# The attention mask as a TensorE product, and six weight chunks split by GpSimd during attention

**Trace summary.** The page is one execution under the profiler, slowest core; times in us unless marked ns, Lnnn a source line. Parts: engine busy times, 40 slices in busy tenths (PEclk is TensorE's granted clock), DMA queues, the critical chain, the costliest instruction groups (busy, mean ns, idle before and its releaser), DMA issues.

```text
span 353.8 us, 5845 instructions
## 1 busy us (share of the span) xinstructions
PE 294.7 (83%) x1757; PEld 189.2 (53%) x1757; DVE 213.6 (60%) x481; ACT 148.5 (42%) x290; POOL 139.8 (40%) x137
## 2 busy tenths in 40 slices
PE   3889689889879809597899999999899999999803
PEld 2668478775345506263456555555466556556501
DVE  2678989997548796398886533324233333333497
ACT  2457175835532702363886434324334343443200
POOL 4689469763000002520244564536345465233000
PEclk9999989998989976899999999999999999999975
DMA  7874369882787311799999879858898897944697
GB/s 230 284 260 136 74 178 262 237 270 67 199 195 112 60 30 41 215 269 191 351 205 314 176 177 162 176 136 159 159 135 203 154 179 179 165 89 107 183 380 253
DMA packets 112812, 65.03 MB, mean 184 GB/s; under 512 B 90688, under 2 KB 104784, under 8 KB 112784
## 3 DMA queue, kind: packets, MB, share of 16 engines
q1 hardware_dynamic: 109040, 54.44, 64.3%
q0 software_dynamic: 3744, 10.23, 11.5%
HBM read 33.57 MB, written 9.45 MB: 122 GB/s over the span
## 4 chain that ended last, share of the span: by engine, by line
PE 50%; DVE 21%; DMA 12%; issue 8%; ACT 5%; SPq 3%; POOL 0%; DVEq 0%; ACTq 0%
PE bank L1143 44%; PE bank L1065 6%; DMA xf<-work 3%; DMA wo<-work 3%; DVE x L1005 2%; DVE hot_lane L963 2%; DMA work<-xrows,g_idx 2%; DVE r L767 2%; DMA x<-in_x_dram 1%; DMA wk<-work 1%; DVE work L693 1%; DMA w_parts<-ybuf 1%; DVE xf L756 1%; DMA work<-work 1%; DVE work L842 1%
## 5 line engine op out<-in xcount | busy, mean ns | idle before, releaser
L1143 PE MATMUL bank<-w_parts,work 128*128 (+1 forms) x468 | 108.8, 383 | 6.1 <-DMA work<-work 4.2
L628 ACT ACTIVATE work<-work 128x512 f16<-128x512 f32 x55 | 34.6, 629 | 106.9 <-DVE work L842 40.7
L1143 PEld LDWEIGHTS bank<-w_parts,work 128*128 128x128 f16 x468 | 46.0, 98 | 55.0 <-issue 4.9
L848 DVE TENSOR_TENSOR work<-work 128x512 f16<-128x512 f32 x55 | 38.0, 690 | 61.9 <-ACT work L628 61.8
L519 POOL DMA_INDIRECT ybuf<-work,s_idx x39 | 40.8, 1046 | 86.8 <-ACT work L635 85.6
L513 POOL DMA_INDIRECT work<-xrows,g_idx x39 | 40.3, 1034 | 73.5 <-DVE s_idx L981 53.4
L1143 PE MATMUL bank<-w_parts,xt 128*128 128x512 f16 x192 | 47.6, 400 | 0.7 <-ACT work L622 0.7
L1143 PE MATMUL bank<-w_parts,wk 128*128 (+1 forms) x228 | 29.7, 283 | 13.4 <-DMA wk<-work 12.4
L842 DVE SCALAR_TENSOR_TENSOR work<-bank,work 128x512 f32<-128x512 f32 x28 | 19.3, 689 | 28.6 <-PE bank L1143 26.5
L1143 PEld LDWEIGHTS bank<-w_parts,wk 128*128 128x128 f16 x228 | 22.6, 101 | 20.8 <-DMA wk<-work 12.8
L1065 PE MATMUL bank<-work 128*128 128x256 f32 x128 | 29.8, 382 | 4.1 <-DVE x L717 1.6
(11 more groups left out here) (158 smaller groups left out, 359.1 us busy)
## 6 DMA issues: line engine op xcount, KB each, us to landing
stage<-in_experts_dram SPq DMA_DIRECT2D x11, 512.0 KB, 5.6
w_parts<-in_experts_dram SPq DMA_DIRECT2D x10, 512.0 KB, 5.2
w_parts<-ybuf SPq DMA_DIRECT2D x8, 512.0 KB, 7.0
hot_lane<-in_experts_dram SPq DMA_DIRECT2D x6, 512.0 KB, 5.3
work<-in_ctx_dk_dram SPq DMA_DIRECT2D x8, 256.0 KB, 3.3
work<-in_cell_mask_dram SPq DMA_DIRECT2D x8, 256.0 KB, 3.6
work<-in_x_dq_dram SPq DMA_DIRECT2D x8, 256.0 KB, 3.9
x<-in_x_dram SPq DMA_DIRECT2D x8, 256.0 KB, 4.6
```

The source lines that it names most:

```text
L628: act.activation(h_parts[n % 2][:, 0:I], h, ACT.Copy).then_inc(hhi_ready, 1)
L848: dve.tensor_tensor(h_parts[n % 2][:, I:2 * I], h, h_parts[n % 2][:, 0:I], ALU.subtract).then_inc(hlo_ready, 1)
L1143: i = pe.matmul(dst, a, w[:, part, :], start=(j == 0 and m == 0), stop=(j == n - 1 and m == 2))
```

**Timings so far.**

- median of 3 runs: 359.15 us (358.93 to 359.77)
- the profiled execution, its time / its span: 355.53 us / 353.8 us
- busy, share of the span: TensorE, VectorE, ScalarE, GpSimd: 83%, 60%, 42%, 40%
- busy in 50 to 60 us (attention): TensorE, VectorE, ScalarE, GpSimd: 10.00, 8.38, 7.52, 8.38 of 10 us
- busy in 70 to 80 us (attention): the same: 8.52, 9.31, 4.60, 6.35 of 10 us
- busy in 200 to 353 us (feed-forward): the same: 134.33, 62.02, 49.24, 58.21 of 153 us

**Computes.**

```python
k_proj = jnp.einsum('bkd,qd->bkq', key, W_k) + b_k
scores = jnp.einsum('bqd,bkd->bqk', query, k_proj)      # query = layernorm(x)
scores = scores + jnp.log(cell_mask) + jnp.log(seq_mask)[:, None, :]
p_attn = softmax(scores)
x = x + (p_attn @ value) @ W_o.T + b_o
xn = layernorm(x); xn = layernorm'(xn)                   # second one for the gate
w = top-2 of softmax(xn' @ gate_w.T), normalised
out = swiglu(xn, shared) + sum_e w[:, e] * swiglu(xn, expert e)
x = x + out
```

**Change tried.** The penalty leaves GpSimd. ScalarE makes a 0/1 bar, `relu(1 - 2^126 * mask)`, in bf16, and TensorE adds `MASKED * identity @ bar` to the scores in PSUM. GpSimd keeps one addition per batch, that of the sequence mask's logarithm. GpSimd now makes the low half of six chunks, one in each of batches 1 to 6, and those chunks are the first six of the order of use. The first six go through stage buffers 0 and 1, the next six through 4 to 9 once each, and the other 15 through 0 to 3 in turn. Each later load stands two chunks further on.

```diff
@@ -33,19 +33,20 @@
 
 
 CHUNKS = 3 * (E + 1)
-ATTN_CHUNKS = {2: 0, 4: 1, 6: 2, 7: 3}
-POOL_CHUNKS = 4
+ATTN_CHUNKS = {b: b - 1 for b in range(1, 7)}
+POOL_CHUNKS = 6
 SEQ = (0, 1, 2, 3, 4, 6, 7, 5, 9, 10, 8, 12, 13, 15, 16, 11, 18, 19, 21, 22, 14, 24, 25, 17, 20, 23, 26)
-STAGE_OF = [k % 2 for k in range(4)] + [4 + k for k in range(6)] + [0, 1, 2, 3] + [4, 5, 6, 7] + [k % 4 for k in range(9)]
+STAGE_OF = [k % 2 for k in range(6)] + [4 + k for k in range(6)] + [k % 4 for k in range(15)]
+EXTRA_END = 12
 LATE_WEIGHTS = 18
 ORDER = ([("s", s) for s in range(10)] + [("e", 0), ("s", 10), ("e", 1), ("s", 11)]
          + [("e", i) for i in range(2, ET)] + [("s", s) for s in range(12, T)])
 FT = len(ORDER)
 SLOT_OF = {tile: n for n, tile in enumerate(ORDER)}
 FIRST, LAST = SLOT_OF["e", 0], SLOT_OF["e", ET - 1]
-SPLITS = {8: (4,)}
-SPLITS.update({n: (2 * n - 13, 2 * n - 12) for n in range(9, 19)})
-SPLITS.update({19: (25,), 20: (26,)})
+SPLITS = {8: (6,), 9: (7,)}
+SPLITS.update({n: (2 * n - 12, 2 * n - 11) for n in range(10, 18)})
+SPLITS.update({n: (n + 6,) for n in range(18, 21)})
 LAG = 3
 TWO_OUT = 12
 DOWNS = {n: (n - LAG,) for n in range(LAG, LAST + 1)}
@@ -122,6 +123,8 @@
         gate_lo = sb("gate_lo", [P, DC, E], F16)
         ident = sb("ident", [P, P])
         ones_b = sb("ones_b", [P, P], BF16)
+        bar = sb("bar", [P, P], BF16)
+        one = sb("one", [P, 1])
         before = sb("before", [P, P], BF16)
         desc = sb("desc", [P, E, T])
         tile_no = sb("tile_no", [1, ET - E, E], BF16)
@@ -136,6 +139,7 @@
         stage += [hot_lane[:, i * T:(i + 1) * T, :].rearrange("p k l -> p (k l)").bitcast(F32) for i in range(2)]
         x_parts = [hot_lane[:, i * 8:(i + 1) * 8, :].rearrange("p (t a c) l -> p t a (c l)", t=QT, a=2) for i in range(2)]
         stage += extra
+        barred = [hot_lane[:, (4 + i) * 4:(5 + i) * 4, :].rearrange("p (t h) l -> p t (h l)", t=QT).bitcast(BF16) for i in range(2)]
         hot_tile = sb("hot_tile", [P, TOP_K * T, ET], F16)
         tiny = sb("tiny", [P, 1])
 
@@ -247,7 +251,6 @@
         k_done, kt_ready, s_done = sem("k_done"), sem("kt_ready"), sem("s_done")
         xb_ready, logm_made, pen_ready, logm_ready = (
             sem("xb_ready"), sem("logm_made"), sem("pen_ready"), sem("logm_ready"))
-        pen_added = sem("pen_added")
         s_masked, max_ready, p_ready = sem("s_masked"), sem("max_ready"), sem("p_ready")
         tp_done, pt_ready, v_done, v_ready, o_done = (
             sem("tp_done"), sem("pt_ready"), sem("v_done"), sem("v_ready"), sem("o_done"))
@@ -309,7 +312,7 @@
                 sp.dma_start(c_dk[q], ix(dk_v, b)).then_inc(dk_loaded[q], 16)
 
             def load_mask(b, q):
-                at_least(sp, logm_ready, b - 1)
+                at_least(sp, pen_ready, b - 1)
                 sp.dma_start(cm[q], ix(cm_v, b)).then_inc(cm_loaded[q], 16)
 
             def load_seq(b, q):
@@ -373,20 +376,18 @@
                     load_xq(b + 2, b % 2)
                     load_mask(b + 2, b % 2)
                     load_seq(b + 2, b % 2)
-                if b == 4:
-                    load_chunk(2)
-                if b == 5:
-                    load_chunk(3)
+                if 2 <= b < 6:
+                    load_chunk(b)
                 if b == 6:
-                    load_chunk(4)
-                    load_chunk(5)
-                if b == 7:
                     load_chunk(6)
                     load_chunk(7)
+                if b == 7:
+                    load_chunk(8)
+                    load_chunk(9)
             store_rows(B - 3)
             store_rows(B - 2)
-            load_chunk(8)
-            load_chunk(9)
+            load_chunk(10)
+            load_chunk(11)
             store_rows(B - 1)
 
             def transpose_h(n):
@@ -400,15 +401,15 @@
                     transpose_rows(expert_of(n) + 4)
                 transpose_h(n)
                 if n == 2:
-                    load_chunk(10)
+                    load_chunk(12)
                 if n == 3:
-                    load_chunk(11)
+                    load_chunk(13)
                 if n == FIRST - 2:
                     transpose_rows(0)
                     transpose_rows(1)
                     sp.wait_ge(inv_done, 1)
-                    load_chunk(12)
-                    load_chunk(13)
+                    load_chunk(14)
+                    load_chunk(15)
                 if n == FIRST - 1:
                     transpose_rows(2)
                     transpose_rows(3)
@@ -433,13 +434,18 @@
 
         @block.gpsimd
         def _(pool):
+            pool.memset(bar[:, :], 0.0).then_inc(tri_zero, 1)
+            pool.memset(one[:, :], 1.0)
             pool.memset(tiny[:, :], TINY).then_inc(consts_made, 1)
+            pool.wait_ge(tri_zero, 1)
+            pool.affine_select(out=bar[:, :], in_=bar[:, :], compare_op=ALU.not_equal, fill=MASKED, base=0,
+                               pattern=[[-1, P]], channel_multiplier=1)
             pool.memset(pad_row, 0.0).then_inc(tri_zero, 1)
-            pool.wait_ge(tri_zero, 1)
+            pool.wait_ge(tri_zero, 2)
             pool.iota(pad_code[:, :], pattern=[[1, 1]], base=N + 1, channel_multiplier=1,
                       allow_small_or_imprecise_dtypes=True).then_inc(consts_made, 1)
             pool.memset(ident[:, :], 0.0).then_inc(tri_zero, 1)
-            pool.wait_ge(tri_zero, 2)
+            pool.wait_ge(tri_zero, 3)
             pool.affine_select(out=ident[:, :], in_=ident[:, :], compare_op=ALU.not_equal, fill=1.0, base=0,
                                pattern=[[-1, P]], channel_multiplier=1).then_inc(consts_made, 1)
 
@@ -453,19 +459,16 @@
 
             def split_lo(c):
 
+                d = SEQ[c]
                 pool.wait_ge(whi_ready, c + 1)
-                pool.tensor_tensor(w_lo[:, c * CH:(c + 1) * CH], stage[STAGE_OF[c]], w_hi[:, c * CH:(c + 1) * CH],
+                pool.tensor_tensor(w_lo[:, d * CH:(d + 1) * CH], stage[STAGE_OF[c]], w_hi[:, d * CH:(d + 1) * CH],
                                    ALU.subtract).then_inc(pool_split, 1)
 
             def masks(b, q):
 
                 pool.wait_ge(logm_made, b + 1)
+                pool.wait_ge(sm_loaded[q], 8 * (b - q) + 16)
                 alone(pool, pool_passed)
-                pool.tensor_scalar(cm[q], cm[q], 0.0, MASKED, ALU.is_le, ALU.mult).then_inc(pen_ready, 1)
-                pool.wait_ge(pen_ready, b + 1)
-                pool.tensor_tensor(log_m[q], log_m[q], cm[q], ALU.add).then_inc(pen_added, 1)
-                pool.wait_ge(sm_loaded[q], 8 * (b - q) + 16)
-                pool.wait_ge(pen_added, b + 1)
                 pool.tensor_tensor(log_m[q], log_m[q],
                                    sm_log[q].rearrange("p (o k) -> p o k", o=1).to_broadcast([P, QT, S]), ALU.add
                                    ).then_inc(logm_ready, 1)
@@ -474,7 +477,7 @@
             pool.memset(ones_b[:, :], 1.0).then_inc(consts_made, 1)
 
             pool.memset(before[:, :], 1.0).then_inc(tri_zero, 1)
-            pool.wait_ge(tri_zero, 3)
+            pool.wait_ge(tri_zero, 4)
             pool.affine_select(out=before[:, :], in_=before[:, :], compare_op=ALU.is_gt, fill=0.0, base=0,
                                pattern=[[1, P]], channel_multiplier=-1).then_inc(consts_made, 1)
             masks(0, 0)
@@ -541,7 +544,7 @@
                 c, buf = SEQ[k], STAGE_OF[k]
                 act.wait_ge(w_loaded[buf], 16 * loads_of(k))
                 if k == LATE_WEIGHTS:
-                    act.wait_ge(wlo_ready, LATE_WEIGHTS - POOL_CHUNKS)
+                    act.wait_ge(wlo_ready, EXTRA_END - POOL_CHUNKS)
                 i = act.activation(w_hi[:, c * CH:(c + 1) * CH], stage[buf], ACT.Copy, scale=SW)
                 if k < POOL_CHUNKS:
                     i = act.activation(stage[buf], stage[buf], ACT.Copy, scale=SW)
@@ -586,6 +589,8 @@
                 act.wait_ge(cm_loaded[q], 8 * (b - q) + 16)
                 at_least(act, s_masked, b - 1)
                 act.activation(log_m[q], cm[q], ACT.Ln, bias=tiny[:, :]).then_inc(logm_made, 1)
+                at_least(act, s_done, b - 1)
+                act.activation(barred[q], cm[q], ACT.Relu, bias=one[:, :], scale=-(2.0 ** 126)).then_inc(pen_ready, 1)
 
             act.wait_ge(consts_made, 3)
             act.wait_ge(sm_in, 16)
@@ -1094,7 +1099,13 @@
                 pe.wait_ge(xq_loaded[q], 8 * (b - q) + 16)
                 pe.wait_ge(kt_ready, b + 1)
                 at_least(pe, s_masked, b)
-                products(two(bank[2][:, :]), x_q[q], k_t).then_inc(s_done, 1)
+                pe.wait_ge(pen_ready, b + 1)
+                for m in range(QT):
+                    dst = two(bank[2][:, :])[:, m, :]
+                    for c in range(DC):
+                        pe.matmul(dst, x_q[q][:, c, m * P:(m + 1) * P], k_t[:, c, :], start=(c == 0), stop=False)
+                    i = pe.matmul(dst, bar[:, :], barred[q][:, m, :], start=False, stop=True)
```

(1 more changed line is left out.)

**Outcome.** Faster: a run takes 2.7% less time than it did.

| | before | after |
|---|---|---|
| median | 359.04 us (357.22 to 359.77, 4 runs) | 349.44 us (347.91 to 350.12, 4 runs) |
| ratio | | 0.9734, 95% interval 0.9683 to 0.9785 |
| profiled execution, its span | 353.8 us | 346.1 us |

The kernel became 9.6 us faster by the medians and 7.7 us by the profiled spans.

The account below looks back on a forecast made before the run. The prediction took attention and its tail, about the first 92 us, to be bound by latency on a chain of waits, with no engine saturated. Terms -4 - 2 + 1 + 1 = -4 us gave 355.1 us, within 351.5 to 359.6.

Parts of the forecast that it names:

- a gain would come from VectorE's small operations on the chain: Attention: no engine saturated, so gain comes from chain latency; 0.17 us operations take 1.39 to 2.06 us while GpSimd is busy.
- 4 of about 9 us of stretching would go: Attention chain, including gate preparation: GpSimd's work falls from roughly 56 to 35 us, taking back 4 us of stretching.
- the last batch gives 2 us: Last attention batch: without its chunk split, ScalarE's two 0.95 us copies and the square's stretching leave the chain, saving 2 us.
- ScalarE and TensorE give 1 us back each: Attention: ScalarE's bars and chunk splits, mostly in waiting time, cost 1 us; TensorE's two bf16 matmuls per batch cost 1 us.
- fewer buffers cost nothing in the feed-forward part: Feed-forward part: two fewer VectorE splits against chunks loaded less far ahead, counted as nothing.
- a slower time, 361.5 us: Chunks from the 17th reuse four buffers, so ScalarE waits for loads and delays TensorE; with fuller ScalarE, 361.5 us; slower: 0.18.

**Why the prediction was right in direction and too small.**

**The main cause.** The time fell mainly because GpSimd no longer runs two mask operations per batch, which removed and moved the two-input GpSimd operations that held VectorE's short norm operations up. With the two operations put back into the changed kernel, into a buffer nobody reads, it took 361.6 us instead of 349.4 (measured apart; before took 359.2 us beside the first and 359.0 beside the second), and attention (second to eighth batch's masking) 58.5 us instead of 51.2. With the masks moved but the chunk splits left as before, the kernel took 353.6 us against 359.2 of before, and attention 48.5 us against 54.8; 1.5 us of that is TensorE's clock, which stayed at 2.4 GHz in that trace and fell for a while in the others. The chunk changes alone, the masks as before, gave no clear difference (358.1 us against 359.2). The second cause is the last batch, which has no split any more: with it put back there, the stretch from the last masking to `find_slots` was 54.7 us instead of 51.6.

**That a gain would come from VectorE's small operations on the chain**: right. In the trace before, the stretched ones on the chain ended within 0.05 us of a GpSimd operation's end. The Trainium skill, on its page "SBUF — State Buffer", section "Who interferes with whom", says that VectorE instructions with two SBUF inputs contend with GpSimd instructions that read SBUF. Of that pair the same page of the Trainium skill says in its section "Summary: rules for kernel authors" that the second one to issue blocks until the first finishes. The traces agree for GpSimd's operations with two inputs (2.08 us for a 0.16 us product). They don't for its fp32 compare with one input, about 1.95 us long: such products took 0.15 to 0.16 us under it, and those that began within 0.2 us of its start 0.46 and 0.59 us in the trace before, ending 1.3 us ahead of its end.

**That 4 of about 9 us of stretching would go, in proportion to GpSimd's busy time (56 to 35 us)**: this step failed. Stretching does not follow busy time. In these traces a hold of over 0.5 us came only with a two-input GpSimd operation at the moment when VectorE did its norm arithmetic. With extra GpSimd work added to the changed kernel, to equal GpSimd time in attention (40.4 and 41.3 us), VectorE needed 43.7 us beside single-input operations and 49.3 us beside two-input additions (the times of those two kernels, 354.7 and 356.1 us, lie too near each other to decide). The removed compare held none of them to its end; but it stood first in GpSimd's row, and in the trace the additions and splits come some 2 us later for it, onto the next batch's norms (taking the compare away alone was not tried). With both operations gone, the same 141 VectorE instructions took 41.3 us instead of 49.9. What VectorE's short operations took beyond their shortest time fell from 16.0 to 4.7 us over the first 100 us, so over two thirds went, where the forecast let under half of 9 us go. The term that was put at 4 us measured 7.3 us of attention when the two operations were put back; with the masks moved alone it was 4.8 us clock aside, the bar's cost already taken off.

**That the last batch gives 2 us**: right in mechanism (2.2 us to the table load), too small in all. The shorter tail also let TensorE start again at full clock. The stretch in which TensorE takes up the first down product, before and after (from:to, length in us, busy time and instructions of TensorE, its weight loads, VectorE, ScalarE and GpSimd, then the granted clock, DMA share and GB/s):

```profile
99.90:105.60 5.70, 5.64 (x25) 2.95 (x26) 2.41 (x4) 2.34 (x4) 0.00 (x0) 0.70 0.63 146
```

```profile
93.50:98.20 4.70, 4.07 (x24) 2.29 (x25) 2.55 (x5) 2.23 (x4) 0.00 (x0) 1.00 0.94 143
```

Before, TensorE had been busy for only 1.19 of the 4.2 us ahead of this stretch, waiting for a transpose, and its granted clock there is 0.70 on average, so it spent part of it at 1.2 GHz; the twelve matmuls behind the first down product took 4.03 us. After, it had been busy for 0.62 of the 2.8 us ahead, the clock stayed at 2.4 GHz, and they took 2.75 us. All three kernels with a split in the last batch took 33.2 us from the first down product to `find_slots`, the five without one 31.7 to 32.5. That third part, about 1 us, was not in the sum. Nor were 0.8 us between the table load and the first down product: 8.3 us before and 7.5 after. That stretch took 8.2 and 8.3 us in the two kernels with the old places of the chunk loads and 7.3 to 7.7 in the six with the new ones; which load makes the difference was not tried.

**That ScalarE and TensorE give 1 us back each**: together near the truth. The six chunks on top of the moved masks lengthened attention from 48.5 to 51.2 us. About 1.5 us of that is TensorE's lower clock between the fourth and the fifth masking (granted 0.80 on average instead of 1.00); the rest is TensorE's wait for the exponentials, 3.8 us instead of 2.5, the exponentials standing behind ScalarE's chunk copies. The bar's products add 0.11 us each to a chain that is TensorE's now, 0.22 us per batch.

**That fewer buffers cost nothing in the feed-forward part, with a slower time, 361.5 us, as the strongest case on the other side**: the sum was right as far as the traces show, and the 361.5 us had no working to compare with. The chain of after does go through chunk loads that wait for their four buffers:

```profile
...
159.92 6.56 DMA hot_lane<-in_experts_dram
166.50 1.07 ACT w_parts L548
...
169.74 7.17 DMA hot_lane<-in_experts_dram
```

but TensorE waited for a split low half only 0.9 us in all, and from `find_slots` (small matmuls early in the feed-forward part) to the end the time is 220.7 before and 220.3 after. One trace of each kernel is a weak measure there: with the old buffers and only the masks moved the same stretch took 223.2 us, and in the other kernels with the new ones 219.8 to 223.5.

**Where the sum fell short.** By the traces, attention up to the last masking gave 3.4 us where the sum had 2 net, the last batch's tail 2.2 where it had 2, and all that follows the table load 2.2 where it had nothing.

**What stays open.** The spans differ by 7.7 us, the medians by 9.6; the other 1.9 us are not accounted for. Why TensorE's clock fell in attention in every trace but that of the moved masks alone is not shown either.

**What to carry to other kernels.**

Work on GpSimd is not free just because GpSimd has idle time: its two-input operations can hold VectorE's short operations for their whole length, so look in the timeline for tiny VectorE instructions that end when a GpSimd one ends, and count those, not GpSimd's busy share. Removing or delaying one GpSimd operation shifts all that stand behind it, so price the phase and not only the operation. And keep optional work out of the last round of a pipeline, where nothing else covers it and where TensorE's granted clock can fall as well (0.70 instead of 1.00 here).

**What the runs showed of the hardware.**

A held VectorE operation can wait for several GpSimd operations in a row. In the trace of the changed kernel with its sixth chunk split moved to the last batch, the timeline of the first batch reads:

```profile
...
15.62 1.26 POOL L456 TENSOR_TENSOR x<-x,bo 128x512 f32<-128x512 f32 x1
16.84 1.25 POOL L472 TENSOR_TENSOR work<-work,sm_logs 128x512 f32<-128x512 f32 x1
18.06 1.25 POOL L456 TENSOR_TENSOR x<-x,bo 128x512 f32<-128x512 f32 x1
```

```profile
...
15.24 4.10 DVE L776 SCALAR_TENSOR_TENSOR rstd<-r 128x2 f32<-128x2 f32 x1
```

An operation that takes 0.16 us undisturbed took 4.10 us, until GpSimd first paused, at 19.31. It began while GpSimd wrote a small table, from 15.16 to 15.63. In the trace of the changed kernel GpSimd's row is the same, and the instruction starts at 15.03, just ahead of that table, and takes 0.16 us. So a shift of 0.2 us decided over 4 us; whether this makes the runs of one kernel lie several us apart was not tested.
